# AdaLN block with retention and a sine FFN on eight cores: gate vectors as columns, DMA transposes for the later tiles, other load orders

### What does this kernel compute?

```python
x = L0_attn_X                                   # (8, 2048, 1024), one batch row a core
mod = (silu(c) @ wmod).reshape(8, 6, 1, -1)     # wmod: 1024 x 6144
sa, ca, ga, sb, cb, gb = (mod[:, i] for i in range(6))
ga = (2 * (ga >= 0) - 1) * maximum(abs(ga), 0.25)      # gb likewise
h = layernorm(x) * (1 + ca) + sa
# retention, 8 heads of 128
q, k, v = h @ Wq, h @ Wk, h @ Wv                # per head
decay = where(n >= m, gamma_h ** (n - m), 0)
ret = ((q @ k.T) / sqrt(128) * decay) @ v
ret = (ret - mean(ret)) * rsqrt(var(ret) + 1e-6)        # per head
x = x + ga * ((silu(h @ W_G) * ret) @ W_O)
h = layernorm(x) * (1 + cb) + sb
hid = h @ W1 + b1                               # 1024 -> 4096
imag = w_imag * sin(theta + hid * 0.1)
act = relu(hid + (cos(theta) * w_real + sin(theta) * w_imag) * imag * 0.1)
x = x + gb * (act @ W2 + b2)
```

### Which lines change?

- The gates ga and gb become columns too: `mod_column` on VectorE for all six vectors, with wmod handed over transposed as a whole. A gate column is clamped as 128 x 8, spread into a diagonal (identity times column), and an all-ones matmul turns it into the row form, which ScalarE copies out of PSUM. The GpSimd sums are gone.
- Later modulation vectors, Wo and b2 are loaded by GpSimd's queue through twelve row slots; x, Wv and x2 stay with SyncE. Multiplying ga into Wo is shared by VectorE (5 blocks) and GpSimd (3).
- From tile 2 on (both parts), hT is written by DMA transposes of hpre, issued by SyncE, and ScalarE applies scale and shift in place (`modulate`). The TensorE transposes of those tiles are gone; tiles 0 and 1 keep them.
- Wv has eight f32 buffers of its own at the start; its centring is shared by VectorE, ScalarE and GpSimd, and eviction of the first values by VectorE and ScalarE. Scale and shift of tile 0 move to ScalarE.
- The third and fourth quarter of W1 are loaded in blocks, as each head of the last tile leaves its part of Wq and Wk.
- The sb, cb and gb sums, the layernorms and the sine constants stand at other points of VectorE's order.

```diff
@@ SyncE
+                def transposed(tt):
+                    for c in range(4):
+                        last = ("x", 4 * tt + c) if tt < 4 else ("x2", 4 * (tt - 4) + c)
+                        sync.wait_ge(s_cons, ITEM[last] + 1)
+                        sync.dma_start_transpose(hT_of(tt)[:, :, c * 128:(c + 1) * 128], hpre[:, c, :]
+                                                 ).then_inc(s_tr[c], 16)
...
+                for k in range(8):
+                    if k == 4:
+                        sync.wait_ge(s_x0n, 4)
+                    sync.dma_start(wvf[k][:, :], Wv_h[k * 128:(k + 1) * 128, :]).then_inc(s_wvf[k], 16)
...
                 for c in range(4):
+                    issue(("x", 8 + c))
+                wait_full(sync, ("k", 7))
+                sync.wait_ge(s_wod, len(WO_DVE))
+                sync.wait_ge(s_wop, len(WO_POOL))
+                transposed(2)
+                for c in range(4):
                     issue(("x", 12 + c))
                 for g in range(8):
                     res_store(g)
-                for k in range(8):
-                    issue(("sb", k))
-                issue(("b2", 0))
-                for k in range(3):
-                    issue(("cb", k))
+                wait_full(sync, ("k", 15))
+                transposed(3)
+                for i in range(4):
+                    issue(("x2", i))
                 for g in range(8):
                     res_store(8 + g)
-                for k in range(3, 8):
-                    issue(("cb", k))
-                for i in range(4):
-                    issue(("x2", i))
+                wait_full(sync, ("k", 23))
+                transposed(4)
...
                     for m in range(8):
+                        if t < 3 and m == 0:
+                            wait_full(sync, ("w1", t, 31))
+                            transposed(5 + t)
                         res_store(32 + 8 * t + m)
@@ GpSimd
                 for k in range(8):
-                    x = gate_loaded(8 + k)
-                    if k == 0:
-                        gpsimd.wait_ge(s_rowc, 2)
-                    after(gpsimd.tensor_tensor(wo[:, k, :], x[:, :], ga[:, :], ALU.mult))
...
+                    row_load("ga", k)
+                wait_full(gpsimd, ("hT", 1, 7))
+                for k in (4, 5):
+                    row_load("wo", k)
+                wait_full(gpsimd, ("k", 7))
+                for k in (6, 7):
+                    row_load("wo", k)
+                for k in range(4):
+                    summed("ga", k)
+                    row_load("wo", k)
+                gpsimd.wait_ge(s_rowc, 2)
+                for k in WO_POOL:
+                    wo_scale_pool(k)
...
+                wait_full(gpsimd, ("wo", 1, 7))
+                row_load("gb", 2)
+                for k in range(3, 8):
+                    summed("gb", k - 3)
+                    row_load("gb", k)
...
-                wait_full(gpsimd, ("q", 31))
-                w1_quarter(2)
-                wait_full(gpsimd, ("k", 31))
-                w1_quarter(3)
-                gpsimd.wait_ge(s_cons, N4)
+                for h in range(8):
+                    wait_full(gpsimd, ("q", 24 + h))
+                    w1_block(2, h)
+                    wait_full(gpsimd, ("k", 24 + h))
+                    w1_block(3, h)
+                gpsimd.wait_ge(s_cons, ITEM[("x2", 3)] + 1)
@@ TensorE
                 def gate_rows(i):
...
-                    tensor.wait_ge(s_gsum, 8 * i + 8)
+                    tensor.wait_ge(s_diag, i + 1)
...
-                        tensor.matmul(psum[3 + half][:, :], ones[:, :], acc[:, half * 512:(half + 1) * 512],
+                        tensor.matmul(psum[3 + half][:, :], ones[:, :], diag[i][:, 4 * half:4 * half + 4, :],
                                       start=True, stop=True).then_inc(s_rowf, 1)
...
-                        if t == 1 and j == 4:
+                        if t == 1 and j == 11:
                             tensor.wait_ge(s_ones, 16)
                             gate_rows(0)
-                        if t == 3 and j == 4:
+                        if t == 3 and j == 12:
                             gate_rows(1)
...
-                        for dk in HT_STEP[t > 0][s]:
-                            transposes_h(t + 1, dk)
+                        for dk in HT_STEP[s] if t == 0 else []:
+                            transposes_h(1, dk)
...
-                            for dk in ([] if m == 0 else [m - 1] if m < 7 else [6, 7]):
-                                transposes_h(5, dk)
...
-                            if t < 3:
-                                for dk in ([m] if m < 6 else [6, 7] if m == 6 else []):
-                                    transposes_h(5 + t, dk)
@@ ScalarE
+                def modulate(tt, dk):
...
+                    if dk == 0:
+                        for c in range(4):
+                            scalar.wait_ge(s_tr[c], 16 * (tt - 1))
...
+                    scalar.activation(hT_of(tt)[:, dk, :], hT_of(tt)[:, dk, :], AF.Identity,
+                                      bias=bi[:, dk:dk + 1], scale=sc[:, dk:dk + 1]).then_inc(s_h2, 1)
@@ VectorE
+                def clamp_column(nm, col, dg):
...
+                    vector.tensor_mul(dg[:, :, :], id_bf[:, :].unsqueeze(1).to_broadcast([128, 8, 128]),
+                                      col[:, :].unsqueeze(2).to_broadcast([128, 8, 128])).then_inc(s_diag, 1)
+
+                def wo_scale(k):
+                    x = row_loaded("wo", k)
+                    vector.tensor_mul(wo[:, k, :], x[:, :], ga[:, :]).then_inc(s_wod, 1)
...
                         if t == 1:
...
+                            if 1 <= j <= 5:
+                                mod_column("ga", j - 1, ga_c)
                             if j == 6:
+                                for k in range(5, 8):
+                                    mod_column("ga", k, ga_c)
+                                clamp_column("ga", ga_c, diag[0])
                                 ln_stats(from_stream(2))
+                                vector.wait_ge(s_rowc, 2)
+                                for k in WO_DVE:
+                                    wo_scale(k)
                                 ln_normalise(2, in_slots(2), s_cons)
...
                         if t == 2:
                             if j == 6:
                                 ln_stats(from_stream(3))
+                                for k in range(4, 8):
+                                    mod_column("sb", k, sb_c)
                                 ln_normalise(3, in_slots(3), s_cons)
...
+                                for k in range(4):
+                                    mod_column("cb", k, cb_c)
+                        if t == 3 and j == 6:
+                            for c in range(4):
+                                ln2_normalise(0, c)
+                            for k in range(8):
+                                mod_column("gb", k, gb_c)
+                            clamp_column("gb", gb_c, diag[1])
+                            b2 = row_loaded("b2", 0)
+                            vector.wait_ge(s_rowc, 4)
+                            vector.tensor_mul(gbb2[:, :], b2[:, :], gb[:, :]).then_inc(s_col, 1)
...
+                        if t == 1 and s % 2 == 1:
+                            mod_column("sb", s // 2, sb_c)
+                        if t == 2 and s % 2 == 1:
+                            mod_column("cb", 4 + s // 2, cb_c)
```

More of the change, by code:

```diff
@@ L68, in stream_table, with row_slot_table @@
     return slot, nth, behind
+def row_slot_table():
+    place = {}
+    for k in range(8):
+        place[("ga", k)] = k
+        place[("wo", k)] = k if k < 4 else k + 4
+    for nm in ("sb", "cb"):
+        for k in range(8):
+            place[(nm, k)] = k % 2
+    for k in range(8):
+        place[("gb", k)] = k % 3
+    place[("b2", 0)] = 2
+    table, count = {}, [0] * 12
+    for key, slot in place.items():
+        table[key] = (slot, count[slot])
+        count[slot] += 1
+    return table
+WO_DVE, WO_POOL = (4, 5, 0, 2, 6), (1, 3, 7)
 def vg_kind(t, j):
@@ L77 @@
 TAIL_GT = {1: 4, 3: 5, 5: 6, 9: 7}
-HT_STEP = {False: [[], [], [], [], [], [0, 1], [2, 3, 4], [5, 6, 7]],
-           True: [[dk] for dk in range(8)]}
+HT_STEP = [[], [], [], [], [], [0, 1], [2, 3, 4], [5, 6, 7]]
+MOD_STEP = [[], [], [0], [1], [2, 3], [4], [5, 6], [7]]
 def bank_table():
@@ L99, in bank_table @@
                 order.append(("wo", t - 1, s))
-            order += [("hT", t + 1, dk) for dk in HT_STEP[t > 0][s]]
+            if t == 0:
+                order += [("hT", 1, dk) for dk in HT_STEP[s]]
     for fk in range(32):
@@ L111, in bank_table @@
         if t == 0:
-            order += [("w2", 0, m) for m in range(8)] + [("hT", 5, dk) for dk in range(8)]
+            order += [("w2", 0, m) for m in range(8)]
         else:
@@ L186, in build_program @@
     slots += [at(f"slot{4 + i}", A + 8192 + 4096 * i, [128, 1024]) for i in range(4)]
```

(145 more changed lines are left out.)

239 lines of the change are left out of this document (100 added, 139 removed).

### What does the profiler show before the change?

How to read it: one execution, slowest core, us unless ns; L and a number is a source line. 1 busy time by engine, 2 the same in 40 slices (tenths; PEclk the granted TensorE clock), 3 DMA queues, 4 the chain that set the end, 5 groups by cost and what they waited for, 6 DMA issues and landing times.

```text
span 967.6 us, 13959 instructions; the slowest of 8 cores (947.6 to 967.6 us)
## 1 busy us (share of the span) xinstructions
PE 811.5 (84%) x4344; PEld 389.4 (40%) x4344; DVE 518.8 (54%) x1008; ACT 310.5 (32%) x726; POOL 181.8 (19%) x170
## 2 busy tenths in 40 slices
PE   1578877449996999179897859999999999999997
PEld 1124433125543554045443324444444444444443
DVE  4685656326666765156655431568424772357532
ACT  2114572116642663036721120243102330123200
POOL 3343782465550002000601100000000000000000
PEclk9899897769998999679999979999999999999999
DMA  8999521544447226922999930421123012110021
GB/s 249 255 318 168 188 73 44 153 146 134 114 129 218 67 67 133 210 81 77 156 183 202 214 72 11 142 66 45 41 69 109 1 44 66 66 44 1 22 66 65
DMA packets 46007, 109.15 MB, mean 113 GB/s; under 512 B 5360, under 2 KB 5744, under 8 KB 45936
## 3 DMA queue, kind: packets, MB, share of 16 engines
q1 hardware_dynamic: 29088, 72.36, 23.8%
q0 software_dynamic: 16128, 35.66, 19.5%
q10 hardware_dynamic: 720, 0.24, 0.1%
HBM read 114.54 MB, written 16.78 MB: 136 GB/s over the span
## 4 chain that ended last, share of the span: by engine, by line
PE 58%; DMA 18%; DVE 8%; POOL 7%; issue 5%; ACT 2%; DVEq 0%; SPq 0%; ACTq 0%; POOLq 0%
PE pb L700 23%; PE pb L746 19%; PE pb L596 7%; DMA slot<-wmod_shift_scale_T 6%; DMA slot<-x_scratch 4%; PE pb L676 3%; DMA gslot<-wmod_gates 2%; POOL gslot L448 2%; DVE slot L1043 2%; DMA gslot<-L_attn_W_O 2%; POOL acc L449 2%; PE pb L585 2%; DMA x_scratch<-xres 2%; DMA xres<-L_attn_X 2%; POOL wo L488 1%
## 5 line engine op out<-in xcount | busy, mean ns | idle before, releaser
L700 PE MATMUL pb<-w2q,act 128*128 128x512 bf16 x1024 | 227.1, 382 | 13.8 <-DVE t L1240 13.8
L746 PE MATMUL pb<-hT,w1q 128*128 128x512 bf16 x1024 | 225.6, 381 | 12.2 <-DVE xres L1141 6.7
L746 PEld LDWEIGHTS pb<-hT,w1q 128*128 128x128 bf16 x1024 | 99.9, 98 | 134.4 <-issue 17.6
L700 PEld LDWEIGHTS pb<-w2q,act 128*128 128x128 bf16 x1024 | 99.8, 98 | 131.8 <-issue 17.2
L941 ACT ACTIVATE u<-pb,be_c 128x512 bf16<-128x512 f32 x128 | 87.8, 687 | 174.9 <-PE pb L746 149.8
L1240 DVE SCALAR_TENSOR_TENSOR t<-u,ap_c,pb 128x512 f32<-128x512 bf16 x128 | 95.5, 746 | 41.2 <-ACT u L941 40.1
L1255 DVE TENSOR_TENSOR t<-pb,gb 128x512 f32<-128x512 f32 x32 | 22.1, 692 | 155.7 <-PE pb L700 155.7
L676 PE MATMUL pb<-wo,gT 128*128 128x512 bf16 x256 | 61.8, 385 | 26.9 <-POOLq L489 26.9
L795 ACT ACTIVATE hT<-pb,sb_c,cb_c 128x512 bf16<-128x512 f32 x32 | 24.6, 776 | 173.4 <-PE pb L531 172.8
L1244 DVE TENSOR_SCALAR act<-t,vecs_sb 128x512 bf16<-128x512 f32 x128 | 62.3, 487 | 13.7
L596 PE MATMUL pb<-hT,wq 128*128 128x512 bf16 x256 | 64.0, 395 | 6.2 <-DVE qring L1085 3.9
(11 more groups left out here) (125 smaller groups left out, 915.3 us busy)
## 6 DMA issues: line engine op xcount, KB each, us to landing
slot<-wmod_shift_scale_T SPq DMA_DIRECT2D x32, 512.0 KB, 12.6
gslot<-wmod_gates POOLq DMA_DIRECT2D x16, 512.0 KB, 4.5
xres<-L_attn_X SPq DMA_DIRECT2D x32, 256.0 KB, 4.4
x_scratch<-xres SPq DMA_DIRECT2D x32, 256.0 KB, 3.4
w1q<-L_ffn_W POOLq DMA_DIRECT2D x32, 256.0 KB, 18.0
slot<-x_scratch SPq DMA_DIRECT2D x16, 512.0 KB, 6.6
w2q<-L_ffn_W POOLq DMA_DIRECT2D x32, 256.0 KB, 28.1
xres<-x_scratch SPq DMA_DIRECT2D x32, 256.0 KB, 3.1
```

Source lines behind the costliest of these rows:

```text
L700: mm = tensor.matmul(p[:, :], act[:, fk, c * 128:(c + 1) * 128], w2[fk // 8][:, fk % 8, half * 512:(half + 1) * 512], start=(first and fk ...
L746: mm = tensor.matmul(p[:, :], w1[q][:, dk, f * 128:(f + 1) * 128], hT0[:, dk, :], start=(dk == 0), stop=(dk == 7))
```

### How long did it take before?

| | |
|---|---|
| time, median of 3 runs | 965.23 us (963.81 to 968.43) |
| profiled execution, its time / span of its slowest core | 969.14 us / 967.6 us |
| spans of the eight cores | 947.6 to 967.6 us |
| granted TensorE clock, mean of this core | 0.942 |
| TensorE busy | 811.5 us, 84% |
| VectorE busy | 518.8 us, 54% |
| ScalarE busy | 310.5 us, 32% |
| GpSimd busy | 181.8 us, 19% |
| DMA moved | 109.15 MB, mean 113 GB/s |

### What was expected?

TensorE was taken to set the pace, standing still in the attention part for modulation vectors. Gains of 30 + 20 + 12 + 6 + 4 + 4 = 76 us from 965 gave 889 us, range 862 to 922.

### Faster or slower?

New time over old: 0.9246, so faster.

The changed kernel takes 891.8 us (891.4 to 895.8) where the kernel before takes 965.2: ratio 0.9246, with a 95% interval of 0.9191 to 0.9300. That is 73.5 us less; 889 had been forecast.

A forecast was written before the change was run, and what follows sets the result against it.

The forecast's parts named there:

- the first gate: Attention part, modulation and scaling of Wo: of 36.6 us of TensorE waits 30 gained, some 6 kept for VectorE's added load.
- later waits of VectorE: TensorE's two waits for a q eviction, VectorE waiting for sb, cb and x2 slots: 15 of 35.4 us kept, 20 gained.
- the transposes: TensorE transposes of six of seven tiles go, 192 of 224 matmuls: 18.6 us, part at low clock after waits, so 12.
- W1 by head: Spreads loads out of a DMA-full stretch; W2 and x2 still collide, much of a 13.8 us wait remains: 6 us gained.
- the start: Start of the kernel, full of DMA: 4 us gained.
- the clock: Granted clock, which falls while TensorE stands, to 0.65 in one stretch: 4 us gained.
- The rival: 24 DMA transposes share SyncE's queue with residual loads and stores; 5 us each beyond slack, 120 us, near 1009; slower 0.04.

### Why was the prediction right?

The forecast was 889 us, 862 to 922, a gain of 76 made of six terms: 30 for the first gate, 20 for later waits of VectorE, 12 for the transposes, 6 for W1 by head, 4 for the start and 4 for the clock. Measured were 891.8 us, ratio 0.9246 (0.9191 to 0.9300), 73.5 us less. The mechanism held where the forecast saw most: TensorE stood still for modulation vectors, and half of the gain is one such stall. That the sum was good to 3 us is in part luck: the first gate and W1 gave more than forecast, the later waits and the start less, and these misses cancel.

The main cause of the gain is the path of the first gate: sum on GpSimd, clamp, then Wo scaled on GpSimd, with TensorE standing until the last block. The kernel before with this path left out, and Wo loaded straight into its place, took 927.9 us instead of 965.1, 37.2 less, half of the whole. In the changed kernel the stretch from the first projection of tile 1 to its first output projection fell from 74.4 us to 36.9. Without most of the sum alone the kernel before gained 13.1 us, so what stands behind the sum, the scaling of Wo above all, was the larger piece, 24.1 by difference. The changed kernel with the scaling on GpSimd alone, but Wo loaded early, took 905.4 us, 13.6 more: so sharing with VectorE gave about half of that piece, and early loads and a gate vector that is ready sooner the rest, not run apart.

Point by point:

- The first gate: the forecast took TensorE's two waits, 9.7 us for the sum and 26.9 for the scaled Wo, kept back 6 for the load on VectorE and counted 30. The load held the next steps back by only 3.2 us (1.4 for Wo and 1.8 for the first q behind it), and the stretch lost its low clock too: 0.65 before, 1.00 after. 37 instead of 30.
- Later waits of VectorE: forecast 20, measured some 13, and all of it in tile 3. Tile 2 takes 95.7 us against 93.9: its sb and cb sums still go through two slots in one block, and VectorE waits for the loads with q uncopied. VectorE after the change, in tile 2:

```profile
250.16 1.23 DVE L1162 SCALAR_TENSOR_TENSOR row<-row,silu_r 128x1024 f32<-128x1024 f32 x1 [1.54 <-DMA row<-wmod_T]
...
255.31 1.23 DVE L1162 SCALAR_TENSOR_TENSOR row<-row,silu_r 128x1024 f32<-128x1024 f32 x1 [3.91 <-DMA row<-wmod_T]
...
262.29 1.22 DVE L1162 SCALAR_TENSOR_TENSOR row<-row,silu_r 128x1024 f32<-128x1024 f32 x1 [5.74 <-DMA row<-wmod_T]
...
263.44 0.69 DVE L1204 CAST qring<-pb 128x512 bf16<-128x512 f32 x1
```

  The q eviction at 263.44 stands behind three sums that each waited for a load, and TensorE waits 10.0 us for it, where it waited 8.7 before. The forecast had said that such a wait would stay; it had not seen that in tile 2 it would eat the whole gain. With the other sums moved into these blocks too the kernel took 913.5 us, 21.7 more: a sum between two heads costs its 1.2 us, the same sum in a block costs a wait for its load as well.

  Tile 3 gave 14.5 of 114.3 us. There the traces point at x2 rather than at the sums: before, most of the 26.7 us wait of TensorE is VectorE waiting for the loads of four x2 tiles ahead of the q eviction; after, SyncE issues these loads ahead of the residual stores of tile 1, and VectorE normalises the four without a wait (first line before, second after):

```profile
DVE hpre L1024 <- DMA slot<-x_scratch: 19.0, 4, 10.3
...
324.77 2.97 DVE L1128 TENSOR_SCALAR hpre<-slot,mv,rstd 128x1024 bf16<-128x1024 f32 x4
```

  What is left there is a wait of 10.9 us for the second gate's diagonal, with its sums behind loads. The order of the x2 loads was not run by itself.
- The transposes: forecast 12 of 18.6 us. With the transposes back on TensorE the changed kernel took 904.1 us, 12.4 more. Its profile has 7.2 of this in W2 of the first three FFN tiles, where TensorE has no idle time to hide them: W2 of the second tile takes 55.3 us instead of 57.0. The forecast had the size, but had not said where it lies.
- W1 by head: forecast 6, and the stage was 13.3 us shorter than before; with the third and fourth quarter of W1 loaded whole behind the last heads the changed kernel took 908.6 us, 16.9 more. This term was mis-sized. The forecast thought only of W2 and x2 colliding; the runs show the residual tiles of X as the larger loss, since VectorE waits for them with W1 results uncopied (15.9 us in this stage with the quarters back, none in the changed kernel).
- The start: forecast 4, measured nothing; the first head starts at 77.9 us instead of 76.9, with the DMA share at 1.00 or above from 25 to 100 us in both traces. The changes to the start, buffers of Wv's own among them, together gained nothing there.
- The clock: forecast 4; no run separates it. The mean granted clock of the profiled core rose from 0.942 to 0.971, and the clearest part of that, in the stretch of the first gate, is inside its 37 us.
- The rival, DMA transposes that hold SyncE's queue and with it the residual tiles, did not come about: the 24 transposes land 4.1 us after issue in the median, and putting them back on TensorE made the kernel slower. The Trainium skill (Advanced Engine Details and Errata, X-Bar Transpose (TRN2)) says that transpose DMAs are as fast as regular ones; the trace agrees, with 4.1 us against 4.7 for a residual load of 256 KB, though that one comes from HBM.

The three parts measured alone make 37.2 + 16.9 + 12.4 = 66.5 of the 73.5 us. The 7 us left are within the spread of the runs, and parts taken from two different kernels need not add up; what the other sums' loads, their places and the order of the x2 loads gave over the kernel before stays open.

### What carries over to other kernels?

An engine that works in program order should not wait for a load while it holds the eviction of a running pipeline: put such work, one piece at a time, between steps that are far enough apart for its load to land (moving eight column sums back into blocks cost 21.7 us here). More slots might do the same; no run tried them. A chain that makes a weight ready (sum, clamp, scale) costs as much as the engine that stands at its end, so load its operands before the scale factor is known: GpSimd took 33.8 us for its eight blocks while it waited for loads between them, and 20.3 with the loads done. Price a large weight load by who else is loading in the same stretch, the small tiles above all, and not by its own lateness.

### What did the runs show that was not expected?

GpSimd and VectorE do not scale Wo side by side. The same block, 128 x 1024 f32 times f32 to bf16, in the changed kernel (start us, us), first on VectorE, then on GpSimd:

```profile
155.30 2.89 DVE L1177 TENSOR_TENSOR wo<-row,ga 128x1024 bf16<-128x1024 f32 x1 [0.18 <-issue]
...
161.41 3.37 DVE L1177 TENSOR_TENSOR wo<-row,ga 128x1024 bf16<-128x1024 f32 x1
...
165.83 1.21 DVE L1177 TENSOR_TENSOR wo<-row,ga 128x1024 bf16<-128x1024 f32 x1
```

```profile
154.75 2.36 POOL L486 TENSOR_TENSOR wo<-row,ga 128x1024 bf16<-128x1024 f32 x1 [10.85 <-ACT ga L886]
...
160.36 3.33 POOL L486 TENSOR_TENSOR wo<-row,ga 128x1024 bf16<-128x1024 f32 x1
```

VectorE needs 1.21 us for a block once GpSimd has finished, and up to 3.37 while GpSimd works at one; GpSimd goes from 2.36 to 3.33. VectorE's first block ends at 158.19, 1.1 us after GpSimd's first (157.11), and its third at 164.78, 1.1 us after GpSimd's last (163.69): it does its work when GpSimd has done. Five blocks at 1.21 and three at 2.36 in turn would be 13.1 us, and the eight took 12.3 (154.75 to 167.04): they took turns. The Trainium skill (SBUF — State Buffer, SBUF: two separate sides) says that the port pair which the two share is an exclusive lock, held for the whole instruction, also by a VectorE operation with two SBUF inputs against a GpSimd one that reads SBUF; the trace agrees with its 1.21 and 3.37 us. Eight blocks on VectorE alone would be 9.7 us, an estimate from 1.21 us a block; it was not tried.
